# The projection stages load the first head of the attention that follows, chunk by chunk

**Trace summary.** The page is one execution under the profiler, slowest core; times in us unless marked ns, Lnnn a source line. Parts: engine busy times, 40 slices in busy tenths (PEclk is TensorE's granted clock), DMA queues, the critical chain, the costliest instruction groups (busy, mean ns, idle before and its releaser), DMA issues. The chain is left out here.

```text
span 5924.9 us, 152705 instructions
## 1 busy us (share of the span) xinstructions
PE 5363.2 (91%) x63724; PEld 3008.2 (51%) x63724; DVE 3890.5 (66%) x7180; ACT 2745.8 (46%) x5442; POOL 892.0 (15%) x699
## 2 busy tenths in 40 slices
PE   7599999999997897799999999987989798979989
PEld 3245555555553564255555555544655455635545
DVE  5599999999993316699999999944234563235422
ACT  1057777777774122277777777761222111112211
POOL 1398840000000012000000000000123100022100
PEclk9789999999998898699999999998999899989989
DMA  6412210101101215101010101003110111036610
GB/s 182 142 57 73 73 55 20 34 20 34 26 13 58 88 35 171 44 25 33 21 34 20 34 22 32 20 10 116 36 43 7 59 43 45 28 88 136 135 57 29
DMA packets 300495, 325.59 MB, mean 55 GB/s; under 512 B 91728, under 2 KB 264016, under 8 KB 291152
## 3 DMA queue, kind: packets, MB, share of 16 engines
q1 hardware_dynamic: 259920, 267.92, 16.0%
q0 software_dynamic: 6624, 33.57, 1.8%
q10 hardware_dynamic: 33312, 14.95, 1.0%
HBM read 204.43 MB, written 111.42 MB: 53 GB/s over the span
## 5 line engine op out<-in xcount | busy, mean ns | idle before, releaser
L396 DVE TENSOR_REDUCE a_piece_max<-a_first_ps 128x1 f32<-128x512 f32 (+3 forms) x4608 | 2686.2, 640 | 328.5 <-PE a_first_ps L280 156.5
L356 ACT ACTIVATE a_exps<-a_second_ps 128x512 f32<-128x512 f32 (+3 forms) x4608 | 2254.5, 567 | 973.4 <-PE a_second_ps L260 550.6
L260 PE MATMUL a_first_ps<-a_k_rows,a_q_rows 96*32 96x512 bf16 (+3 forms) x18432 | 1895.6, 372 | 124.2 <-DMA a_v_cols<-v_cols 102.2
L260 PE MATMUL a_second_ps<-a_q_rows,a_k_rows 98*32 98x512 bf16 (+3 forms) x18432 | 1881.8, 363 | 10.9 <-ACT a_exps L356 10.7
L304 PE MATMUL a_acc_ps<-a_exps,a_v_cols 128*32 128x512 f32 (+3 forms) x9216 | 1193.5, 557 | 0.5 <-ACT a_exps L356 0.5
L260 PEld LDWEIGHTS a_first_ps<-a_k_rows,a_q_rows 96*32 96x32 bf16 x18432 | 666.1, 96 | 692.7 <-DVE a_piece_max L396 316.6
L260 PEld LDWEIGHTS a_second_ps<-a_q_rows,a_k_rows 98*32 98x32 bf16 x18432 | 687.3, 96 | 637.0 <-ACT a_exps L356 269.6
L1075 PE MATMUL f_up_ps<-f_xt,f_wi 128*128 128x512 f32 x896 | 411.0, 602 | 6.2 <-DMA f_bias_out<-in_L_ffn_down_bias_dram 6.2
L929 POOL MEMSET m_spread<- 16x256 f32 x2 | 0.6, 302 | 2687.6 <-POOLq L2273 2687.6
L1086 PE MATMUL f_y_ps<-f_wd,f_act_t 128*128 128x256 f32 x1792 | 392.1, 379 | 0.0
L304 PEld LDWEIGHTS a_acc_ps<-a_exps,a_v_cols 128*32 128x32 f32 x9216 | 332.0, 110 | 71.6 <-ACT a_exps L356 0.9
(11 more groups left out here) (229 smaller groups left out, 4753.1 us busy)
## 6 DMA issues: line engine op xcount, KB each, us to landing
v_cols<-p_v_tiles SPq DMA_DIRECT2D x16, 1024.0 KB, 6.9
a_v_cols<-v_cols SPq DMA_DIRECT2D x32, 512.0 KB
f_raw<-x SPq DMA_DIRECT2D x32, 512.0 KB, 4.5
q_parts<-p_parts SPq DMA_DIRECT2D x32, 384.0 KB, 2.7
k_parts<-p_parts SPq DMA_DIRECT2D x32, 384.0 KB, 2.6
a_q_rows<-q_parts SPq DMA_DIRECT2D x32, 384.0 KB
a_k_rows<-k_parts SPq DMA_DIRECT2D x32, 384.0 KB
x<-f_y SPq DMA_DIRECT2D x24, 512.0 KB, 3.2
```

The lines of the kernel that those rows point to most:

```text
L260: done = pe.matmul(out[c:c + 32], left[:, c:c + 32], right, start=start, stop=stop, tile_position=(0, c))
L356: nc.scalar.activation(exps[:, t % NE, start:BANK], second_ps[:, t % NS, start:BANK], ACT.Exp, scale=HD ** -0.5).then_inc(exp_ready, 1)
L396: nc.vector.reduce_max(piece_max[:, qt, piece:piece + 1], first_ps[:, slot, 0:width], AX.X).then_inc(first_read, 1)
```

**Timings so far.**

| | us |
|---|---|
| median of 3 runs | 5928.28 |
| lowest, highest | 5919.88, 5931.27 |
| profiled execution, its own time | 5927.13 |
| its span, first to last instruction | 5924.9 |
| PE busy | 5363.2 (91%) |
| DVE busy | 3890.5 (66%) |
| ACT busy | 2745.8 (46%) |
| POOL busy | 892.0 (15%) |

**Computes.**

```python
x = x + _L0_attn_a_ref(_layernorm(x), W_qkv, W_o)
x = x + _L0_ffn_ref(_layernorm(x), ...)
x = x + _L0_attn_b_ref(_layernorm(x), W_Q, W_K, W_V, W_O)
x = x + _L0_ffn_ref(_layernorm(x), ...)
# ... linear attention, FFN, attention over heads, FFN

# the softmax attention, per head
Q, K = apply_rope(Q), apply_rope(K)          # first block alone
scores = jnp.einsum('bhqd,bhkd->bhqk', Q, K) / jnp.sqrt(16)
scores = jnp.where(causal, scores, -jnp.inf)
out = jnp.einsum('bhqk,bhkd->bhqd', jax.nn.softmax(scores), V)
```

**Modification.** The tiles `q_rows`, `k_rows` and `v_cols` move out of `attention` into an object `HeadRows`, made before the project stage and kept until the attention's end, with the seven DMAs as its method `load`, which can now take a range of tokens. A semaphore `first_loaded` outlives the stage too.

In `project`, SP calls `load_first_head(i)` for each chunk: it waits until the V store and the four parts stores of chunk i have landed and then loads that chunk's 512 columns of head 0 with seven DMAs (rows of 1 KB, values of 512 B). In chunk i + 1 this stands behind the x load and ahead of the V store; for the last chunk it stands at the end of the stage, where its landing isn't waited for. SP's loop over pairs of chunks is written out.

In `attention`, SP no longer loads head 0. It loads head 1, waits for all eight chunk loads of head 0, and raises `loaded[0]` itself. TensorE's wait for `loaded[0]` is as before.

The core of the diff, and the new class:

```diff
+class HeadRows:
+        self.q, self.k = sb("q_rows", [P, 3, S], BF16), sb("k_rows", [P, 3, S], BF16)
+        self.v = sb("v_cols", [P, 3, TILES, VW], F32)
+        self.first_loaded = first_loaded
+
+    def load(self, sp, slot, q, k, v, cols, tiles, full):
+        rows_q, rows_k = self.q[:, slot, cols], self.k[:, slot, cols]
+        sp.dma_start(rows_q[0:3 * HD], q[:, :, cols]).then_inc(full, DMA)
+        sp.dma_start(rows_k[0:3 * HD], k[0][:, cols].partition_broadcast(3)).then_inc(full, DMA)
+        sp.dma_start(rows_q[3 * HD:5 * HD], q[0:2, :, cols]).then_inc(full, DMA)
+        sp.dma_start(rows_k[3 * HD:5 * HD], k[1][:, cols].partition_broadcast(2)).then_inc(full, DMA)
+        sp.dma_start(rows_q[5 * HD:6 * HD], q[0][:, cols]).then_inc(full, DMA)
+        sp.dma_start(rows_k[5 * HD:6 * HD], k[2][:, cols]).then_inc(full, DMA)
+        sp.dma_start(self.v[:, slot, tiles], v[:, tiles]).then_inc(full, DMA)
...
 # attention, SP
-            load(Head(0, 0))
             load(Head(0, 1))
+            sp.wait_ge(rows.first_loaded, CHUNKS * LOADED)
+            sp.sem_inc(loaded[0], LOADED)
...
 # project, SP
             def work(n, load_later):
                 sp.wait_ge(front.normed_ready, n.past(TPC, TPC))
                 load_later(table=False)
+                if n.r:
+                    load_first_head(n.r - 1)
                 sp.wait_ge(v_read, n.at(2, 4))
...
-            two_ahead(sp, load, work, load_weights)
-            sp.wait_ge(v_stored, 1 + CHUNKS * DMA)
-            for b in range(2):
-                sp.wait_ge(parts_stored[b], 1 + CHUNKS * 2 * DMA)
+            def load_first_head(i):
+                sp.wait_ge(v_stored, 1 + (i + 1) * DMA)
+                for b in range(2):
+                    sp.wait_ge(parts_stored[b], 1 + (i + 1) * 2 * DMA)
+                q, k = (t.rearrange("a (h d) s -> h a d s", d=HD)[0] for t in (q_parts, k_parts))
+                rows.load(sp, 0, q, k, v_cols_dram[0], slice(i * CHUNK, (i + 1) * CHUNK), slice(i * TPC, (i + 1) * TPC),
+                          rows.first_loaded)
+
+            load(Chunk(0, 0))
+            load_weights()
+            load(Chunk(0, 1))
+            for i in range(CHUNKS):
+                work(Chunk(0, i), (lambda n=Chunk(0, i + 2), **what: load(n, **what)) if i + 2 < CHUNKS else nothing)
+            load_first_head(CHUNKS - 1)
```

More of the change, by code:

```diff
@@ L130, in second_pass_rounds, with __init__, sb, attention @@
     return list(zip(*[tiles(p) + tiles(S // BANK - 1 - p) for p in range(4)]))
-def attention(nc, sem, tag, q_parts, k_parts, v_cols_dram, heads_out, consts, beside=None):
+class HeadRows:
+    def __init__(self, nc, ctx, tag, first_loaded):
+        def sb(name, shape, dt):
+            return ctx.enter_context(nc.sbuf_tensor(f"{tag}_{name}", shape, dt))
+        self.q, self.k = sb("q_rows", [P, 3, S], BF16), sb("k_rows", [P, 3, S], BF16)
[10 more added lines that the diff above has]
+        sp.dma_start(self.v[:, slot, tiles], v[:, tiles]).then_inc(full, DMA)
+def attention(nc, sem, tag, q_parts, k_parts, v_cols_dram, heads_out, consts, rows, beside=None):
     ident_bf, ident_f, mask_first, mask_second = consts
@@ L164, in ps @@
             return ctx.enter_context(nc.psum_tensor(f"{tag}_{name}", shape, F32))
-        q_rows = sb("q_rows", [P, 3, S], BF16)
-        k_rows = sb("k_rows", [P, 3, S], BF16)
-        v_cols = sb("v_cols", [P, 3, TILES, VW], F32)
+        q_rows, k_rows, v_cols = rows.q, rows.k, rows.v
         exps = sb("exps", [P, NE, BANK], F32)
@@ L196, in load @@
             def load(h):
[L197 to L204, removed]
+                n = h.index
+                rows.load(sp, h.slot, q_parts[n], k_parts[n], v_cols_dram[n], slice(0, S), slice(0, TILES), loaded[h.slot])
             def store_shift(h, n):
@@ L673, in swapped_columns, with project @@
         eng.tensor_copy(b[:, :, half], a[:, :, 1 - half]).then_inc(done, 1)
-def project(nc, sem, tag, x, ident, q_parts, k_parts, v_cols_dram, weights, rotary=None):
+def project(nc, sem, tag, x, ident, q_parts, k_parts, v_cols_dram, weights, rows, rotary=None):
     with ExitStack() as ctx:
@@ L2277, in _, with first_attention @@
                     pool.sem_clear(s)
-def first_attention(nc, sem, ins, by_head, v_cols, heads_out, consts, w_con_t, folded):
+def first_attention(nc, sem, ins, by_head, v_cols, heads_out, consts, rows, w_con_t, folded):
     with ExitStack() as ctx:
@@ L2285, in first_attention @@
                                   ins["L0_ffn_down_weights"], *folded)
-        attention(nc, sem, "a0", *by_head, v_cols, heads_out, consts, beside)
+        attention(nc, sem, "a0", *by_head, v_cols, heads_out, consts, rows, beside)
 def program(nc, ins, out):
@@ L2316, in program @@
                      for n in ("rows_loaded", "line_loaded", "pair_loaded0", "pair_loaded1", "stored")]
+        first_loaded = [ctx.enter_context(nc.semaphore(f"first_loaded{i}")) for i in range(2)]
         scale = 1.0 / 127.0
@@ L2326, in program @@
         x0 = ins["L0_attn_a_x"].rearrange("b s d -> (b s) d")
-        run_stage(nc, project, "p0", x0, ident, q_parts, k_parts, v_cols,
-                [wqkv_t[:, i * D:(i + 1) * D] for i in range(3)], rotary=(ins["cos0"], ins["sin0"]))
-        run_stage(nc, first_attention, ins, by_head, v_cols, heads_out, consts, w_con_t, (fold_sems, w_up0, bias0, w_down0_t))
+        with ExitStack() as held:
+            rows = HeadRows(nc, held, "a0", first_loaded[0])
+            run_stage(nc, project, "p0", x0, ident, q_parts, k_parts, v_cols,
+                      [wqkv_t[:, i * D:(i + 1) * D] for i in range(3)], rows, rotary=(ins["cos0"], ins["sin0"]))
+            run_stage(nc, first_attention, ins, by_head, v_cols, heads_out, consts, rows, w_con_t,
+                      (fold_sems, w_up0, bias0, w_down0_t))
         run_stage(nc, turn_weights, "turn2", ident, [(w_down0_t, w_down0, None)])
@@ L2334, in program @@
         run_stage(nc, feed_forward, "f0", xs[0], xs[1], ident, **ffn0)
-        run_stage(nc, project, "p1", xs[1], ident, q_parts, k_parts, v_cols, [w1_t[n] for n in "QKV"])
-        run_stage(nc, attention, "a1", *by_head, v_cols, heads_out, consts)
+        with ExitStack() as held:
+            rows = HeadRows(nc, held, "a1", first_loaded[1])
+            run_stage(nc, project, "p1", xs[1], ident, q_parts, k_parts, v_cols, [w1_t[n] for n in "QKV"], rows)
+            run_stage(nc, attention, "a1", *by_head, v_cols, heads_out, consts, rows)
         run_stage(nc, merge_heads, "m1", xs[1], xs[2], heads_out, w1_t["O"])
```

**Effect.** Run time went down by 0.58%.

The change makes the kernel faster. The changed kernel takes 5895.76 us (median of 4 runs, 5891.24 to 5899.2) beside 5929.77 us of the kernel before on the same chip (4 runs), a ratio of 0.9942 with a 95% interval of 0.993 to 0.9953: 34 us less. The forecast was 5900 us in a range of 5874 to 5927. The profiled execution took 5899.2 us, 27.9 less than that of the kernel before, against a forecast of 26.6 less; its span is 5897.3 us, 27.6 less.

A forecast was written before the change was run, and what follows sets the result against it. TensorE, busy 91% of the span, was taken as the bound, so only its waits at the attention starts could pay. Terms -66.3 + 9.2 + 18.1 + 12.4 = -26.6 us took 5927.1 to 5900.5 us, range 5874 to 5927.

The forecast's parts named there:

- Starts of the attention: Opening of a0 and a1 to first matmul falls from 44.9 and 31.8 us to 5.2; together 66.3 us gained.
- Ends of the stages: After the last k_parts landing SP issues seven more loads, hidden by nothing: 4.6 us lost each, 9.2 in all.
- p1's chain: In p1, landing, seven issues, V store, q store and units make a period 18.7 us for 16.1; loss 18.1 us.
- p0's chain: In p0, k1 to the third unit's CAST takes 14.2 us against 12.43; 1.8 us a chunk, 12.4 us lost.
- DVE has no idle time here to catch up with: In p0, DVE cannot recover the added wait, so each of seven chunks loses the full 1.8 us.
- rival B: TensorE's clock falls in longer gaps: 21 us more in p0, some 5 in p1, about 5927 us; chance 0.14.
- Engine load of the wide DMAs: What 1 KB rows on three engines cost in the project stages: between nothing added and 22 us a chunk.
- The cheap end: Chunk loads cost by bytes: busiest engine 2.8 us, less than the 4.6 us of issues, so nothing is added.
- the pile on the lowest engines: In p0, wide loads on the same few engines might delay the V store, 7 us more; left out of the sum.
- A (loops absorb): Project loops hide issues and later V store, periods stay at 16 and 20, only ends pay: 5870 us; chance 0.17.
- C (SP stalls in head 1's issues): At both attention starts SP stalls while earlier loads fill the queue, 7 us each: 5915 us; chance 0.07.
- D (slower, by rows): Chunk loads cost by rows on the busiest engine, delaying the V store, 5.0 us more per chain: 5970 us; chance 0.09.

The follow-up runs named there:

- e3_two_behind: Changed kernel, but ahead of the V store SP loads the chunk two before, so its wait is gone and the seven issues stay; 5883.73 us, ratio 0.9926.
- e6_wait_only: Changed kernel with the seven loads moved behind the third unit's store and only the wait kept ahead of the V store; 5878.54 us, ratio 0.9921.
- e4_pieces: Kernel before, each head loaded by twelve DMAs of 16 rows and one of the values, nothing loaded in project stages; 5918.66 us, ratio 0.9987.

**Why the prediction was right.**

The time fell within the stated range and the gains and losses lie where they were forecast, but one step failed and one rival came in part. That the total is so close (27.9 us less for 26.6) is partly luck: the forecast terms came to 31.9 less, and 4.3 us were lost where nothing was forecast.

- **Starts of the attention.** Forecast 5.2 us from opening to matmul, measured 4.8 in both. The seven issues took 4.2 us (255.73 to 259.89) and not 4.6, and the last chunk's load had landed, as taken.
- **Ends of the stages.** Forecast 4.6 us each, measured 4.2 and 4.1, again the shorter issues.
- **p1's chain.** Forecast 18.7 us a period, measured 19.0 (132.7 / 7). The terms were off in both directions: landing of k1 3.3 us and not 2.6 (3.2 to 3.3 in the five chunks with an x load behind k1, 2.5 to 2.6 in the three without); the issues 4.2 and not 4.6; V store to CAST 6.6 for 6.5; the rest 4.9 for 5.0. e3_two_behind and e6_wait_only show that wait and issues cost far less singly than together, as terms of one chain do.
- **p0's chain.** Here a step failed: the loss is 7.1 us and not 12.4. The way from k1 to the CAST came out as worked out, 14.5 us in the chunk shown (180.49 to 194.99) and 14.2 in the mean of the seven, and so DVE does stand, 2.08 us in that chunk. What failed is "DVE has no idle time here to catch up with": from the CAST to the next k1 it took 7.1 us (to 202.09) where it took 8.1 before, and so in six of the seven chunks. In the kernel before, the subtraction behind that CAST takes 1.52 us, while POOL still cuts its unit:

```profile
189.52 1.21 POOL L770 TENSOR_TENSOR p_parts<-p_rest,p_parts 128x512 bf16<-128x512 f32 x1
189.76 1.52 DVE L765 TENSOR_TENSOR p_rest<-p_value,p_parts 128x512 f32<-128x512 f32 x1
```

  After the wait POOL has finished, and the subtraction takes 0.69:

```profile
193.46 1.16 POOL L796 TENSOR_TENSOR p_parts<-p_rest,p_parts 128x512 bf16<-128x512 f32 x1
```

  That op ends at 194.62, before the subtraction at 195.45. It is so in all seven chunks: 1.52 to 1.53 us beside POOL's operation before, 0.69 behind it after, and 0.69 for every other such subtraction in them. That POOL is the reason rests on this coincidence; no run isolates it. So in six chunks 1 us of each stall of some 2 us comes back. In the seventh the way from the CAST to k1 grew to 8.8 us, by rival B below.
- **Engine load of the wide DMAs.** The cheap end was taken and it holds: the V stores behind the loads land as on idle engines, here the eight of p1:

```profile
L749 SPq DMA_DIRECT2D v_cols<-p_v_tiles x8: 367/430/433, 2216.5 to 2353.6; - x8
...
DMA to landing us min/median/max: 5.0/5.2/5.7
```

  In p0 it is 5.1 to 5.2 us over seven chunks, so nothing of the loads remains ahead of the V store. That the wide loads use few engines is borne out by e4_pieces, where pieces of 16 rows raise the DMA share from 0.19 to 0.99. The Trainium skill (DMA: Bandwidth & Descriptors, "Why a DMA increments its semaphore by 16 and not by 1") has the slowest dimension of both sides set the number of engines; by that rule the 0.99 agrees, and the 7 us that the pile on the lowest engines might have added in p0 did not come. (In e3_two_behind, where no wait stands ahead of the loads, the V stores of p0 behind them land after 5.2 to 6.1 us.)
- **The rivals.** A (loops absorb): p1's periods are 19.0 and not 16. B (the clock) came in small part. Of six groups of four matmuls behind the transposes in p0, four take 1.88 us as in the kernel before or, in the first chunk, 3.36 for 2.99; this one stands behind a shorter gap:

```profile
191.04 1.09 PE L602 MATMUL p_turned_ps<-ident,p_normed 128*128 128x128 f32 x8 [1.67 <-DVE p_normed L594]
191.97 1.88 PE L841 MATMUL p_pair_ps<-p_xt,p_wk 128*128 128x512 f32 x4
```

But two, behind gaps of 2.88 and 3.12 us, take 3.50 and 3.62 us where they took 1.88, which is the sign that the prediction named. Behind the second of them DVE waits for TensorE:

```profile
214.20 3.62 PE L841 MATMUL p_pair_ps<-p_xt,p_wk 128*128 128x512 f32 x4
...
219.84 0.69 DVE L890 TENSOR_TENSOR p_rot_a<-p_pair_ps,p_cos_sin 128x512 f32<-128x512 f32 x1 [1.53 <-PE p_pair_ps L841]
```

The granted clock over the seven periods fell from 0.98 to 0.94 in p0 and from 0.92 to 0.85 in p1. Of the 21 us that B has for p0 some 1.7 show in a chunk's time (8.8 for 7.1 us); in p1 its share is not isolated. C (SP stalls in head 1's issues): no issue at the start took more than 0.71 us. D (slower, by rows): no V store behind the loads took more than 5.7 us to land, where D has 5.0 us added to each chain.

**What to carry to other kernels.**

When a load is moved ahead in a queue, its issues and its wait go to whoever stands behind it: look for the instruction behind it whose landing another engine waits for, and put the load where that chain has slack; here the same seven DMAs cost 20 us in p1 at one place and 2 to 5 at another. Wait for what the load reads and no more, and raise the flag for the consumer before anything it doesn't need. A long wait for a load can also be the shape of the load: before preloading across a stage, see how many DMA engines it uses.

**What was not expected of the hardware.**

- With 16-row pieces all 16 engines were busy (share 0.99) and moved 131 GB/s, against 285 GB/s for a store of 128 partitions. The same rows loaded over three engines moved 71 GB/s. So five times the engines gave 1.8 times the rate (131 / 71).
- With each later head's 2 MB loaded in such pieces TensorE lost about 1 us a load beside the kernel before, whose slower loads go over three engines. The cause is open: in the kernel before, a DMA share of 1.06 over 3 us cost TensorE nothing.
- DVE's 128x512 subtraction took 1.52 us beside a POOL operation on a tile of that size and 0.69 without, in all seven chunks of p0, so that a stall of DVE was half repaid.
- At one place in p0 four matmuls took 1.88 us behind a gap of 2.99 us in one chunk and 3.50 behind one of 2.88 in another: the granted clock did not follow the length of the gap before them alone.
